# First layer's experts: begin from 32 known slots after 48 sent tiles, and store wide results from the row-load queue

**Profiler page.** The page is one execution under the profiler, slowest core; times in us unless marked ns, Lnnn a source line. Parts: engine busy times, 40 slices in busy tenths (PEclk is TensorE's granted clock), DMA queues, the critical chain, the costliest instruction groups (busy, mean ns, idle before and its releaser), DMA issues. The chain is left out here.

```text
span 947.8 us, 27557 instructions
## 1 busy us (share of the span) xinstructions
PE 799.3 (84%) x9492; PEld 662.4 (70%) x9492; DVE 648.2 (68%) x2164; ACT 575.8 (61%) x1341; POOL 522.2 (55%) x644
## 2 busy tenths in 40 slices
PE   2799999999999749999990887888859979779996
PEld 1577777777777538999980555555548878669996
DVE  5678888888888826687453689998845565335555
ACT  2689888898888535566661677777756632123332
POOL 5012156656664756657646777777001636627777
PEclk9999999999999869999995899999979999989999
DMA  7010111111111824544332333333040213245441
GB/s 230 24 36 29 33 52 64 61 60 61 61 61 50 271 85 144 182 155 135 128 102 75 79 77 84 76 82 78 16 162 19 101 61 143 107 150 146 140 117 53
DMA packets 71573, 89.74 MB, mean 95 GB/s; under 512 B 23809, under 2 KB 54022, under 8 KB 70945
## 3 DMA queue, kind: packets, MB, share of 16 engines
q1 hardware_dynamic: 52864, 48.45, 17.2%
q0 software_dynamic: 17152, 39.36, 12.2%
q10 hardware_dynamic: 1440, 0.43, 0.3%
HBM read 50.47 MB, written 34.03 MB: 89 GB/s over the span
## 5 line engine op out<-in xcount | busy, mean ns | idle before, releaser
L774 POOL DMA_INDIRECT a_got<-f_rows_out,f_pos_out x128 | 123.0, 961 | 41.5 <-issue 35.4
L1178 POOL DMA_INDIRECT f_rows_in<-f_xn_all,f_pos_i x104 | 101.5, 976 | 37.7 <-issue 27.9
L1936 POOL DMA_INDIRECT out<-f1e_y,f1e_ids x72 | 76.4, 1061 | 41.6 <-DVE f1e_y L1975 24.9
L1178 POOL DMA_INDIRECT f_rows_in<-f1r_xn_all,f_pos_i x64 | 61.4, 960 | 67.1 <-DVEq L1243 30.7
L391 DVE TENSOR_REDUCE a_mx<-a_ps_s 128x16 f32<-128x1024 f32 x64 | 77.7, 1214 | 15.4 <-PE a_ps_s L611 15.4
L624 PE MATMUL a_ps_t<-ident,a_pr 128*128 128x128 f32 x512 | 76.5, 285 | 12.6 <-ACT a_both L561 6.9
L1792 ACT ACTIVATE f0e_hT<-f0e_ps_h,f0e_w 128x256 f32<-128x256 f32 (+1 forms) x160 | 63.7, 449 | 38.4 <-PE f0e_ps_h L1850 38.4
L624 PEld LDWEIGHTS a_ps_t<-ident,a_pr 128*128 128x128 f32 x512 | 56.4, 143 | 34.5 <-ACT a_pr L524 20.1
L531 ACT ACTIVATE a_prT<-a_ps_t 128x512 f32<-128x512 f32 x128 | 69.4, 594 | 17.7 <-PE a_ps_t L624 17.7
L1850 PE MATMUL f0e_ps_h<-f0e_xT,f0e_w 128*128 128x256 f32 (+1 forms) x320 | 77.9, 367 | 2.4 <-ACT f0e_xT L1760 1.8
L399 DVE TENSOR_TENSOR a_pr<-a_ps_s,a_mx 128x1024 f32<-128x1024 f32 x64 | 78.3, 1224 | 2.2
(11 more groups left out here) (334 smaller groups left out, 2031.5 us busy)
## 6 DMA issues: line engine op xcount, KB each, us to landing
f1e_x<-f_rows_in SPq DMA_DIRECT2D x32, 272.0 KB, 2.8
f0e_x<-f_rows_in SPq DMA_DIRECT2D x64, 128.0 KB, 2.1
f_rows_out<-f0e_y POOLq DMA_DIRECT2D x64, 128.0 KB, 2.2
f_w<-in_f_w SPq DMA_DIRECT2D x16, 257.0 KB
x_sb<-in_x SPq DMA_DIRECT2D x4, 1024.0 KB, 6.1
ctxT<-in_ctxT SPq DMA_DIRECT2D x32, 128.0 KB, 5.2
a_kx<-a_kb SPq DMA_DIRECT2D x128, 32.0 KB
a_ctxT<-in_ctxT SPq DMA_DIRECT2D x32, 128.0 KB
```

Source lines behind the costliest of these rows:

```text
L774: pool.indirect_dma_start(got[:, n, k, :], None, N.rows_out[:, :], bass.IndirectOffsetOnAxis(ap=N.pos_out[:, k, t:t + 1], axis=0)).then_in ...
L1178: pool.indirect_dma_start(N.rows_in, bass.IndirectOffsetOnAxis(ap=N.pos_i[:, k, t:t + 1], axis=0), self.xn_all[:, t, :], None).then_inc(se ...
L1936: pool.indirect_dma_start(rows_of_out, bass.IndirectOffsetOnAxis(ap=ids[:, n, u:u + 1], axis=0), y[:, n, u, :], None, bounds_check=B * S - ...
```

**Old kernel.**

| | us |
|---|---|
| median of 3 executions | 949.09 (949.06 to 952.93) |
| span of the profiled execution | 947.8 |
| PE busy | 799.3 (84%) |
| VectorE busy | 648.2 (68%) |
| ScalarE busy | 575.8 (61%) |
| GpSimd busy | 522.2 (55%) |

**Reference program.**

```python
x = x + _L0_xattn_ref(_layernorm(x), ctx, ctx, mask0, ...)   # 16 heads
x = x + _L0_ffn_ref(_layernorm(x), Wr, br, W1, b1, W2, b2)   # 16 experts, top 2
x = x + _L1_xattn_ref(_layernorm(x), ctx, mask1, ...)        # 2 heads
x = x + _L1_ffn_ref(_layernorm(x), ...)                      # 8 experts, top 1, and a shared one
...
def _L0_ffn_ref(x, Wr, br, W1, b1, W2, b2):
    probs = jax.nn.softmax(xt @ Wr + br, axis=-1)
    w, idx = jax.lax.top_k(probs, 2)
    w = w / jnp.clip(jnp.sum(w, axis=-1, keepdims=True), 1e-09)
    h = jax.nn.gelu(jnp.einsum('td,edh->teh', xt, W1) + b1, approximate=False)
    o = jnp.einsum('teh,eho->teo', h, W2) + b2
    y = xt + jnp.einsum('teo,te->to', o, comb)               # comb holds w at idx
```

**Change tried.**

`EARLY` goes from 52 tiles to 48 and `KNOWN` from 36 slots to 32. The attention phase then sends at most 48 tiles, and the expert phase sends the other 16 (32 transfers, 24 before), all of them ahead of anything else on the GpSimd queue. The stores of the 64 wide slots move from GpSimd to the SyncE queue, where the store of slot J-5 follows the load of slot J. The narrow ones stay on GpSimd, with semaphores of their own.

```diff
-EARLY = 52
-KNOWN = 36
+EARLY = 48
+KNOWN = 32
...
-                tiles = min(2 if i < 24 else 3, max(placed, default=0) - sent)
+                tiles = min(2 if i < 24 else 3, min(max(placed, default=0), EARLY) - sent)
...
                     sp.dma_start(x[:, n, 0:u, :], N.rows_in[bass.ds(rows[n], u * P), :].rearrange("(p u) c -> p u c", p=P)).then_inc(loaded[n], 16)
+                    if NB < J <= N.pairs + NB:
+                        store(J - NB - 1)
+
+            def store(J):
+
+                n, first = J % NB, SLOT * J
+                sp.wait_ge(y_ready, J + 1)
+                sp.dma_start(N.rows_out[first:first + SLOT, :].rearrange("(p u) c -> p u c", p=P), y[:, n, :, :]).then_inc(stored[n], 16)
...
-            for n in range(SENT_FIRST):
+            for n in range((TILES - EARLY) * N.top):
                 send(n)
-            for J in range(NS):
-                store(J)
-                if SENT_FIRST + J < (TILES - EARLY) * N.top:
-                    send(SENT_FIRST + J)
-                if FIRST_SUM <= J < FIRST_SUM + GROUPS:
-                    add_norm(J - FIRST_SUM)
+            for G in range(GROUPS):
+                pool.wait_ge(y_ready, FIRST_SUM + G)
+                add_norm(G)
+            for J in range(N.pairs, NS):
+                n, first = J % NB, SLOT * N.pairs + P * (J - N.pairs)
+                pool.wait_ge(y_ready, J + 1)
+                pool.dma_start(N.rows_out[first:first + P, :], y[:, n, 0, :]).then_inc(single_stored[n], 16)
...
-                        if needed(16 * (i if n else i - 1)):
-                            dve.wait_ge(stored[l], 16 * (i if n else i - 1))
+                        uses = i if n else i - 1
+                        if uses > PAIRED:
+                            dve.wait_ge(single_stored[l], 16 * (uses - PAIRED))
+                        elif needed(uses):
+                            dve.wait_ge(stored[l], 16 * uses)
```

More of the change, by code:

```diff
@@ L1551, in late_routing_and_experts @@
     CHUNK = 4
-    SENT_FIRST = 4
     FIRST_SUM = 28
@@ L1574, in late_routing_and_experts @@
         stored = [sem(f"stored{i}") for i in range(NB)]
+        single_stored = [sem(f"single_stored{i}") for i in range(NB)]
         xT_done, xT_ready, w_ready = sem("xT_done"), sem("xT_ready"), sem("w_ready")
@@ L1627, in add_norm @@
                 pool.tensor_tensor(R.x[:, t, :], R.x[:, t, :], N.xn_all[:, t, :], ALU.add).then_inc(x2_done, 1)
[L1629 to L1634, removed]
             clear_stale(pool, R)
@@ L1642, in _ @@
             pool.tensor_tensor(K.away[:, :], K.minus[:, :], K.rstd[:, :], ALU.mult).then_inc(away_ready, 1)
-            for n in range(SENT_FIRST):
+            for n in range((TILES - EARLY) * N.top):
                 send(n)
-            for J in range(NS):
-                store(J)
-                if SENT_FIRST + J < (TILES - EARLY) * N.top:
-                    send(SENT_FIRST + J)
-                if FIRST_SUM <= J < FIRST_SUM + GROUPS:
-                    add_norm(J - FIRST_SUM)
+            for G in range(GROUPS):
[5 more added lines that the diff above has]
+                pool.dma_start(N.rows_out[first:first + P, :], y[:, n, 0, :]).then_inc(single_stored[n], 16)
             pool.wait_ge(x2_done, GROUPS)
             for n in range(NB):
-                pool.wait_ge(stored[n], 16 * ALL)
+                pool.wait_ge(stored[n], 16 * PAIRED)
+                pool.wait_ge(single_stored[n], 16 * (ALL - PAIRED))
         @block.vector
```

**After the run.** The edit cost 1.0% of the run time.

The change made the kernel slower. The median went from 949.85 us to 959.96 us (six executions each), a ratio of 1.010 with a 95% interval of 1.0081 to 1.0118. The profiled execution took 958.61 us, with a span of 956.9 us beside 947.8.

A forecast was written before the change was run, and what follows sets the result against it. GpSimd's late sends were taken to bound the border and TensorE the expert phase. From 949.1 us, 9 gained at the border and 1 lost on the SyncE queue gave 941.1, predicted as 941 us, range 937.5 to 945.

The forecast's parts named there:

- The way of the gain at the border: First attention to experts: eight sends of 1.25 us leave, VectorE's table becomes last; gain 8.5 to 9.5 us, taken 9.
- TensorE sets the pace of the expert phase: Expert phase: TensorE busy all 20.00 us of a 20 us window; moving stores off GpSimd gives nothing back.
- the price on the SyncE queue: Expert-phase row loads: loads stand behind older stores and, at slot 32, fresh blanks; stall 0 to 2 us, taken 1.
- The way to the other side: 64 wide slots: period stretches from about 2.2 to 2.5 us, 19 us more, ending at 959; slower by over 0.5%: 0.05.
- the first gain: Border between first attention and its experts: the 9 us forecast from fewer late sends, counted in full at the end.
- The sum: Whole kernel: 949.1 - 9 at the border + 1 for the SyncE queue = 941.1 us.

The follow-up runs named there:

- the second pair of profiles: Kernels before and after the change, both unchanged, each profiled a second time, one execution each: 948.48 and 956.74 us.
- all eight profiles: Kernels before and after, profiled twice each, plus the follow-up kernels; second layer's routing 132.2 to 132.3 us with 52 tiles, 134.0 to 137.1 with 48.
- the first pair of profiles: Original profiles of the kernels before and after the change, one execution each: spans 947.8 and 956.9 us.

**Why the prediction was wrong.**

The prediction was 941 us, with faster as the likely outcome; the kernel took 959.96 us beside 949.85.

**The way of the gain at the border was right, its size in part by luck.** It said that eight indirect sends of 1.25 us leave the end of the first attention, that VectorE's slot table becomes the last step, and that 9 us are gained. The first row load of the expert phase went from 342.4 to 333.4 us. But in the second pair of profiles it went from 340.2 to 333.6, a gain of 6.6 us: the last send of the kernel before started at 335.77 us there and not at 337.97. The 9 us rest on a profile whose sends ended late.

**TensorE sets the pace of the expert phase: right where the row-load queue has no blanks to issue.** Blanks are writes of zeros behind the last rows of the experts, in four groups of four. From slot 33 on a slot takes 1.975 us with its store on either queue, and 32 sends in a row on GpSimd were over at 376 us, well ahead of slot 32.

**The failed step is the price on the SyncE queue: "a stall of 0 to 2 us may show; I take 1".** It measured 12.7 us in four pauses of TensorE, 1.7, 2.3, 3.3 and 5.4 us at slots 18, 22, 26 and 30. This is the main cause of the slower kernel: four times the queue that loads the rows also issues four blank writes, and with the stores added in the same queue it comes too late to the next load. With the blanks moved to the GpSimd queue and all else kept, the phase of the first experts took 160.0 us and not 172.3 (159.3 in the kernel before), and the kernel 947.45 us. Of the 18.9 us between the forecast and 959.96, the pauses make 11.7 (12.7 against 1). With the stores moved alone and the border left as it was, the pauses were there and the kernel took 963.43 us; with the earlier start alone (48 tiles and 32 slots, all stores on GpSimd) there were none, and it took 946.59.

The prediction looked at one blank group only, the last, where the landing of the blanks is newly waited for; the queue did wait 1.2 us for it. That group is the dearest, but the three others cost 7.3 us together. It also counted a single wait where two things add up. One is that a store waits in the queue for its result, and what stands behind it waits as well: with each store one slot later in the queue the pauses shrank from 12.7 to 7.2 us. The Trainium skill, "DMA: Bandwidth & Descriptors", section "Anatomy of one DMA — SWDGE (gpsimd) path", states that a wait on a semaphore happens on the issuing sequencer before dispatch; the trace agrees, as in the store that was issued only at 383.85 us, when its result was there, with a blank group behind it at 385.72 and the next load behind that at 389.19. The other is the queue's own work: at least 8.93 us for four loads, four stores, four blanks and two readings of row numbers, beside TensorE's 7.9 us for four slots. Most of this could have been had from the trace before, where a blank group (1.93 us), its readings (1.56 us each) and the pace of loads that do not wait (0.54 us) sum to 7.0 us; a store's issue, 0.49 us, was taken as free, and a slot was taken at 2.2 us where TensorE takes 1.975.

**The way to the other side that it named was another one.** It feared a longer period of all 64 wide slots, 19 us. From slot 33 on the period did not change; 12.7 of the 13.3 us lost lie in the four pauses.

**What the first gain is worth is less than its size.** The sum counts the 9 us at the border as 9 us of the end. The whole change with the blanks moved to GpSimd has the border's gain and loses 0.7 us in the expert phase, which would be 8 us less (6 by the second pair of profiles); its median is only 1.7 us below the kernel before (947.45 and 949.13), not clear of the noise, with single executions from 941.84 to 951.63. The earlier start alone gained 2.5 us by medians, though its one profile shows a border 11.9 us earlier. The times go with the mean granted clock: 0.961 in the fastest, 0.947 in the slowest. In the profile of the kernel with the blanks moved 2.4 us went in the second layer's routing and 1.2 in the last experts. Which stretches lose the clock in the slower executions is open, as only one execution of this kernel was profiled. In all eight profiles the second layer's routing took 132.2 to 132.3 us where 52 tiles were sent ahead and 134.0 to 137.1 where 48 were, so part of the loss may follow from the earlier border; that was not shown. Open too is about 1 us of the 10.1 that the change cost by medians: the first pair of profiles accounts for 9.1 (-8.9 border, +13.0 first experts, +4.8 routing, and 0.3 in the two others together), the second for 8.3.

**What to carry to other kernels.**

Before a store is moved to a queue that also carries loads, add up the queue's issue time over the busiest stretch, with register reads and rare extras such as blanks, and compare it with what the bounding engine needs for the same slots: 8.9 us or more against 7.9 stopped TensorE, even where no store had to wait for its result. A store that waits for its result holds back every load behind it, so place it where the result is there already, and put rare extras on a queue that is idle at that time. A gain at a border is measured by phases, not by the end alone, since the clock can take part of it back later.

**What the runs showed of the hardware that was not expected.**

After a pause of 3.54 us TensorE's four matmuls took 1.91 us in place of 1.03, so a late load can cost more than its pause: the slot's result came 5.4 us late. After pauses of 2.08 and 3.13 us in the same phase they took 1.03.

The same pause in the same code can leave the clock at 1.00 or not: 2.95 us ahead of the rank matmuls cost nothing in the kernel before, and in one profile of the kernel after the granted clock was 0.66 in the 5 us from its end on. The Trainium skill, "TensorE: Matmul & The Clock Gate", section "Part 1: The HAM clock gate (the "warmup" mystery)", says that the gate's timing is not tied to the start of the kernel and differs from run to run. By that rule the second profile of the kernel after should show other stretches at half clock, and the trace agrees: none at that place, and some 5 us more at the start of that phase. The three profiles with 52 tiles, on the other hand, agree to 0.1 us in that phase, so a part that belongs to the kernel is not ruled out. The page's two levels, 1.2 and 2.4 GHz, are the ones seen here: 1.91 and 1.03 us for the same matmuls.
